# Masks from ScalarE, queries with the other sign, and a new order of the first tile's tables in a paged attention kernel

## The chip, the core and the metric

The kernel runs on one core of a Trainium2 chip. The metric is device time in microseconds (us) for one execution, all of it on the chip. The core has TensorE (PE, matrix products and transposes into PSUM), VectorE (DVE), ScalarE (ACT), GpSimd (POOL) and SyncE (SP, which here only issues transfers). They run side by side and wait for each other through counters (semaphores). Sixteen DMA engines carry out the transfers that SyncE, ScalarE and GpSimd issue.

## What is computed

64 batches of 32 tokens with 512 features go through a residual attention block with a paged cache, then through a small residual block whose weights are picked by session. Of the first block:

```python
q = rmsnorm(x @ Wq.T, q_norm_w); k = rmsnorm(x @ Wk.T, k_norm_w); v = x @ Wv.T   # 32 and 8 heads of 128
pos = cache_seqlens[:, None] + arange(32)          # from 207 to 1675
q, k = rope(q, pos), rope(k, pos)                  # cos and sin of pos / 10000 ** (2 i / 128)
kc, vc = k_cache[block_table], v_cache[block_table]            # 16 pages of 32 keys: L = 512
valid = arange(512) < cache_seqlens[:, None]       # the 32 new keys are always valid
scores = q @ concat(kc, k).T / sqrt(128)           # 4 query heads share a key head
scores = where(valid, scores, -1e30)
o = softmax(scores) @ concat(vc, v)
x = x + o @ Wo.T
```

The second block adds `gelu(x @ W[session] + b[session]) @ W2 + b2` under two masks. The change doesn't touch it.

## The kernel before

**Tiles and passes.** A tile is four batches (4 x 32 = 128 tokens, one to a partition); there are 16 (`NT`). The 8 key heads are taken in pairs, so the program makes four passes over the 16 tiles, 64 tiles in all, numbered T (t within a pass). A tile has eight units u: batch u // 2, key head u % 2 of the pair, with four query heads. After the last pass comes the second block ("L1").

**A unit.** TensorE makes the scores of 544 keys (512 cached, 32 new) in PSUM (`pS`). VectorE adds the mask, scales and reduces in one instruction, L940 (`masked`): `PB = (pS + MASK) * -SCALE` and its smallest value per row, `BIAS`. ScalarE makes `exp(-PB + BIAS)` with a row sum (L738). VectorE divides (L953, L955). TensorE turns the weights (`pPT`, `pPN`), ScalarE and VectorE copy them, and TensorE multiplies with the values (`pO`), whose two fp32 parts are copied out (`OTH` by ScalarE, `OTL` by VectorE). Since products run on split fp32 numbers, each operand has a high part made by a copy on ScalarE and a low part made by a subtraction on VectorE or GpSimd: `XH`/`XL` for x, `QTH`/`QTL` for turned queries, `KN` for turned new keys, `WH`/`WL` and `WOH`/`WOL` for weights, and the cache's keys, which are split once and kept in DRAM as `kd`.

**The mask** (L927, `mask`) is one VectorE instruction for each batch of each tile, 256 in all: `min(RAMP + LENB, 0)`, with `RAMP = -(key + 0.5) * BIG` and `LENB = length * BIG`. It is made in every odd unit for the next batch, in one of two buffers, and covers the 512 cached keys.

**Beside the units** each tile carries the next tile's projection, norm (`squares`, L974 and L978; `normalise`, L985 and L997), rotation (`rope`, on GpSimd, with VectorE's product with the sine) and turning. Even tiles of the first three passes also split one chunk of the next pass's keys (`KIN` to `KOUT`: `kh`, `kl`). Tile t = 1 splits the output weights (`woh`, `wol`), tiles t = 14 and 15 the next pass's projection weights (`wh`, `wl`).

**Order and queues.** Each engine's program is a list written out by hand; a per-unit table (`PROJ`, `OUTP`, `HIGH`, `LOW`, `SLOTS`) says where the side work goes. Key pages (64 KB each, 16 for a batch) are read from `kd` by SyncE for batches 0, 2 and 3 of the next tile, and by ScalarE for batch 1, in units 3 to 7 (`load_k`; L352 reads their places, L356 issues). Values are gathered by GpSimd.

**The start.** SyncE and ScalarE load weights and the first eight key chunks; both parts are stored to `kd` by SyncE (L368), and after all have landed SyncE reads the pages of batches 0, 1 and 2 (`d_kd`). VectorE makes the angles of tile 0 (`angles(0, 1)`), later those of all tiles (`angles(0, NT)`, L1034 to L1043, in the buffers `PTS` and `PN`). ScalarE makes their sines and cosines into `TRIG`, which lies in the value buffers of batches 2 and 3; SyncE stores them to the DRAM table `tabd` (L446). Each tile's part is read back as `TAB` (L387). Tile 0 has its own, made directly.

## Time and profile before

| | us |
|---|---|
| median of three runs (2399.98 to 2407.19) | 2403.85 |
| the profiled execution | 2403.28 |
| its span, first to last instruction | 2401.4 |
| PE busy | 2300.1 (96%) |
| PE weight loads busy | 2066.1 (86%) |
| DVE busy | 1873.7 (78%) |
| ACT busy | 1139.9 (47%) |
| POOL busy | 1118.8 (47%) |

The median and the profiled execution differ by 0.6 us, so the trace may stand for the runs. Busy time counts when an engine has an instruction in work, and a matmul's end is modelled, so 96% doesn't say that TensorE is at its peak. The issue of a DMA isn't in the busy time; it shows as rows of the engine's queue, SPq or ACTq. The mean granted clock of TensorE was 0.989 of full speed. The 16 DMA engines moved 215 GB/s on average.

In a row of a timeline, numbers are the start and the duration in us; "x3" says that three like instructions are merged; in brackets stands how long the engine was idle before and what ended it. A group by line has the count, the busy us, the mean ns of one, and the idle time before.

### The profile page before, as it was taken

The page shows a single profiled execution, that of the slowest core. Times are in us where ns is not written, and L with a number is a line of the kernel's source. Part 1 is how long each engine was busy: PE and PEld are TensorE (multiplying, and loading weights), DVE is VectorE, ACT ScalarE, POOL GpSimd, SP SyncE. Part 2 cuts the span into 40 slices and gives each one's busy share as a digit, 9 for nine tenths or more (in the row PEclk, how much of TensorE's full clock was granted, in tenths as well). Part 3 has the DMA queues.
Part 4 walks back from the last instruction along what each step waited for, and adds up shares of the span by engine and source line. Part 5 has one row for each costly group of instructions (what it writes and reads, how often), then busy time and mean ns, then how long its engine had stood idle before and what let it go on. Part 6 is the DMA issues. An engine that isn't in the chain of part 4 may idle for free.

```text
span 2401.4 us, 59468 instructions
## 1 busy us (share of the span) xinstructions
PE 2300.1 (96%) x15361; PEld 2066.1 (86%) x15361; DVE 1873.7 (78%) x6237; ACT 1139.9 (47%) x2726; POOL 1118.8 (47%) x1335
## 2 busy tenths in 40 slices
PE   3799999999999999999999999999999999999996
PEld 3689999998889999999898999999888999999981
DVE  6587778778788778777878778877878877877767
ACT  3344444444554444444454444444445444444445
POOL 2354445445455445444545444544545544544450
PEclk7899999999999999999999999999999999999999
DMA  7777777778877777777777777777887767767753
GB/s 239 220 217 215 223 211 217 205 218 237 241 228 219 217 213 220 208 223 219 242 228 222 214 222 209 217 206 216 240 235 232 213 203 211 206 198 207 204 163 127
DMA packets 723785, 516.60 MB, mean 215 GB/s; under 512 B 82368, under 2 KB 648784, under 8 KB 723664
## 3 DMA queue, kind: packets, MB, share of 16 engines
q1 hardware_dynamic: 539296, 310.91, 44.7%
q0 software_dynamic: 37408, 134.78, 18.6%
q10 hardware_dynamic: 146960, 69.53, 10.3%
q8 instruction: 48, 0.79, 0.1%
q14 instruction: 73, 0.60, 0.1%
HBM read 475.59 MB, written 39.32 MB: 214 GB/s over the span
## 4 chain that ended last, share of the span: by engine, by line
PE 75%; DVE 10%; SPq 5%; issue 4%; ACT 2%; DMA 2%; ACTq 2%; POOL 0%; DVEq 0%; POOLq 0%
PE pF L1220 29%; PE pO L1312 16%; PE pS L1220 13%; PE pPT L1293 8%; PE pO L1313 4%; SPq L356 3%; DVE PB L940 3%; PE pQ L1265 2%; PE pPN L1294 2%; DVE QU L985 1%; DVE MASK L927 1%; DVE QU L974 1%; ACTq L356 1%; ACT PB L738 1%; SPq L352 1%
## 5 line engine op out<-in xcount | busy, mean ns | idle before, releaser
L738 ACT ACTIVATE PB<-PB,BIAS 128x544 f32<-128x544 f32 x512 | 384.2, 750 | 673.1 <-DVE BIAS L940 672.5
L1312 PEld LDWEIGHTS pO<-PTS,VV 128*128 128x128 f32 x4096 | 525.6, 192 | 85.6 <-DVE OTL L923 54.9
L940 DVE CUSTOM_DVE_ANT_0 PB<-pS,MASK 128x544 f32<-128x544 f32 x512 | 369.8, 722 | 285.5 <-PE pS L1220 276.3
L1312 PE MATMUL pO<-PTS,VV 128*128 128x128 f32 x4096 | 548.1, 277 | 36.7 <-DVE OTL L923 35.6
L604 POOL DMA_INDIRECT VV<-in_vc,IDXC x256 | 267.6, 1045 | 555.3 <-PE pO L1313 356.8
L1220 PE MATMUL pS<-KK,QTH 128*128 128x288 f32 (+1 forms) x2048 | 457.0, 312 | 2.1 <-POOL KK L618 1.2
L625 POOL TENSOR_TENSOR RSTD<-RV,EXPO 128x4 f32<-128x4 f32 (+1 forms) x192 | 181.8, 947 | 456.0 <-DVE RV L978 456.0
L1293 PE MATMUL pPT<-IDENT,PB 128*128 128x128 f32 x2048 | 334.6, 286 | 2.7 <-DVE PB L955 2.4
L637 POOL TENSOR_TENSOR QU<-QU,TAB 128x512 f32<-128x512 f32 (+1 forms) x192 | 266.8, 1390 | 143.1 <-DVE QU L985 135.2
L1220 PE MATMUL pF<-WH,XH 128*128 128x512 f32 x768 | 315.1, 410 | 17.8 <-DVE WL L923 13.7
L1220 PEld LDWEIGHTS pS<-KK,QTH 128*128 128x128 f32 x2048 | 322.2, 191 | 3.0 <-issue 2.8
L1220 PE MATMUL pF<-WH,XL 128*128 128x512 f32 x768 | 315.1, 410 | 0.0
L955 DVE TENSOR_SCALAR PB<-PB,RS 128x544 f32<-128x544 f32 x512 | 299.6, 585 | 18.1
L1220 PE MATMUL pF<-WL,XH 128*128 128x512 f32 x768 | 308.5, 402 | 0.0
L1220 PE MATMUL pS<-KK,QTL 128*128 128x288 f32 (+1 forms) x1024 | 298.3, 291 | 0.0
L722 ACT ACTIVATE PTS<-pPT 128x512 f32<-128x512 f32 x512 | 296.3, 579 | 0.3 <-PE pPN L1294 0.3
L1293 PEld LDWEIGHTS pPT<-IDENT,PB 128*128 128x128 f32 x2048 | 288.0, 209 | 5.6 <-DVE PB L955 4.6
L722 ACT ACTIVATE OTH<-pO 128x128 fp32r<-128x128 f32 x512 | 140.8, 275 | 235.1 <-PE pO L1313 183.0
L1220 PE MATMUL pF<-WOH,OTH 128*128 128x512 f32 x512 | 213.6, 417 | 0.7 <-DVE OTL L923 0.7
L1220 PE MATMUL pF<-WOL,OTH 128*128 128x512 f32 x512 | 207.5, 405 | 0.0
L1220 PE MATMUL pF<-WOH,OTL 128*128 128x512 f32 x512 | 202.7, 396 | 0.0
L1313 PE MATMUL pO<-PN,VN 128*128 128x128 f32 x1024 | 198.7, 276 | 0.0
(109 smaller groups left out, 3847.2 us busy)
## 6 DMA issues: line engine op xcount, KB each, us to landing
KK<-kd SPq DMA_DIRECT2D x3088, 64.0 KB
KK<-kd ACTq DMA_DIRECT2D x1008, 64.0 KB
accd<-ACC SPq DMA_DIRECT2D x64, 256.0 KB, 3.4
XR<-in_xT SPq DMA_DIRECT2D x63, 256.0 KB
kd<-KOUT SPq DMA_DIRECT2D x25, 512.0 KB, 3.3
ACC<-accd SPq DMA_DIRECT2D x48, 256.0 KB
STAGE<-in_wqkv SPq DMA_DIRECT2D x13, 512.0 KB
KIN<-in_kT SPq DMA_DIRECT2D x25, 256.0 KB, 3.8
```

The source lines that it names most:

```text
L356: e.dma_start(KK[:, b, lo + i, :, :, :].rearrange("p h l k -> p (h l k)").bitcast(U8), kd_bytes[bass.ds(at, PAGE_BYTES)].rearrange("(d n) ...
L604: nc.gpsimd.indirect_dma_start(out=VV[:, b, :, :].rearrange("p k c -> p (k c)"), out_offset=None, in_=vc, in_offset=bass.IndirectOffsetOnA ...
L625: nc.gpsimd.tensor_tensor(RSTD[:, h0:h0 + n], RV[:, h0:h0 + n], EXPO[:, 0:n], ALU.pow).then_inc(g_rstd, 1)
L637: nc.gpsimd.tensor_tensor(u, by_half(QN[:, cols], n), c, ALU.mult).then_inc(g_u, 1)
L722: return nc.scalar.activation(dst, src, ACT.Copy, **kw)
L738: nc.scalar.activation(PB[:, u % 2, :], PB[:, u % 2, :], ACT.Exp, bias=BIAS[:, u:u + 1], scale=-1.0, accum_out=RSUM[:, u:u + 1]).then_inc( ...
L940: nc.vector.tensor_tensor_reduce(out=PB[:, u % 2, :], in0=pSC, in1=MASK[:, u // 2 % 2, :], scale=-SCALE, scalar=3e38, op0=ALU.add, op1=ALU ...
L955: nc.vector.tensor_scalar(PB[:, u % 2, :], PB[:, u % 2, :], RS[:, u:u + 1], None, ALU.mult).then_inc(v_norm, 1)
L1220: last = mm(dst, a, b, start=(i == 0), stop=(i == total - 1))
L1293: turn(pPT[:, k * P:(k + 1) * P], PB4[:, u % 2, k, :], IDENT[:, :])
L1312: mm(pO[:, 0:P], VV[:, b, k, hk * D:(hk + 1) * D], PTS[:, u % 2, k, :], start=(k == 0), stop=False)
L1313: mm(pO[:, 0:P], VN[:, par, hk * D:(hk + 1) * D], PN[:, u, :], start=False, stop=True).then_inc(t_pv, 1)
```

## The change

1. **Masks.** VectorE's `mask` goes. ScalarE makes `Relu(-RAMP + LENB)` with `LENB = -length * BIG` as its bias column: the same numbers with the other sign. It stands behind the copy of the turned weights in unit 0 (for batch 1), 2 (batch 2), 5 (batch 3) and 6 (batch 0 of the next tile), by `MASK_AT`.
2. **Sign.** The norm weights of the queries are multiplied by -1 once, so queries and scores come with the other sign, and L940 scales by `SCALE` instead of `-SCALE`.
3. **Angles in two halves.** The first eight tiles' angles are made at the very start in place of tile 0's alone, and their sines on ScalarE ahead of the first projections' copies. The second half follows the second turned queries on VectorE, while key pages load. Stores to `tabd` are halved likewise, the first ahead of the key pages.
4. **Pages and table.** The second half of batch 0's pages is issued by ScalarE. SyncE reads the table of tile 1 right behind the second store, after both halves have landed, ahead of batch 2's pages; the read behind batch 3's pages goes for tile 0. The first x split of tile 1 (`xl(1)`) is now VectorE's last work before tile 0.

SyncE's program from the first key pages, before (`KK` are the pages, `STAGE` the output weights, `SESS` small tables):

```order
L352 TENSOR_LOAD PLACE [waits d_kd,v_place]
L356 DMA KK<-kd 128x512 x16
L352 TENSOR_LOAD PLACE
L356 DMA KK<-kd 128x512 x16
L352 TENSOR_LOAD PLACE
L356 DMA KK<-kd 128x512 x16
L446 DMA tabd<-VV 128x16x64 [waits a_sin] x2
L391 DMA STAGE<-in_wo 128x1024 [waits v_wl]
L450 DMA SESS<-in_sess_b 64x1
L452 DMA SESSC<-in_sess_c 32x16 x4
L352 TENSOR_LOAD PLACE [waits d_tabs1,d_tabs0]
L356 DMA KK<-kd 128x512 x8
```

and now, from the first store of the angle tables (`tabd`):

```order
L443 DMA tabd<-VV 128x8x64 [waits a_sin] x2
L338 DMA XR<-in_xT 128x512 [waits v_xl]
L353 TENSOR_LOAD PLACE [waits d_kd,v_place]
L357 DMA KK<-kd 128x512 x8
L353 TENSOR_LOAD PLACE
L357 DMA KK<-kd 128x512 x16
L443 DMA tabd<-VV 128x8x64 [waits a_sin] x2
L388 DMA TAB<-tabd 128x128 [waits g_rope,d_tabs1,d_tabs0]
L353 TENSOR_LOAD PLACE
L357 DMA KK<-kd 128x512 x16
L392 DMA STAGE<-in_wo 128x1024 [waits v_wl]
```

The store of all tables stood behind three batches of pages. Now one half stands ahead of them and one behind batch 1's, with the table's read and its wait for both stores behind it, then batch 2. Eight pages of batch 0 have gone.

ScalarE's program in units 5 and 6 of tile 0, before:

```order
L738 ACTIVATE PB,RSUM<-PB,BIAS 128x544 [waits v_max]
L722 ACTIVATE PTS<-pPT 128x512 [waits t_pt]
L352 TENSOR_LOAD PLACE
L356 DMA KK<-kd 128x512 x3
L722 ACTIVATE KN<-pQ 128x256 [waits g_new,t_qt]
L722 ACTIVATE OTH<-pO 128x4x32 [waits t_pv]
L738 ACTIVATE PB,RSUM<-PB,BIAS 128x544 [waits v_max]
L722 ACTIVATE PTS<-pPT 128x512 [waits t_pt]
```

and now:

```order
L759 ACTIVATE PB,RSUM<-PB,BIAS 128x544 [waits v_max]
L736 ACTIVATE PTS<-pPT 128x512 [waits t_pt]
L748 ACTIVATE MASK<-RAMP,LENB 128x512
L353 TENSOR_LOAD PLACE
L357 DMA KK<-kd 128x512 x3
L736 ACTIVATE KN<-pQ 128x256 [waits g_new,t_qt]
L736 ACTIVATE OTH<-pO 128x4x32 [waits t_pv]
L759 ACTIVATE PB,RSUM<-PB,BIAS 128x544 [waits v_max]
L736 ACTIVATE PTS<-pPT 128x512 [waits t_pt]
L748 ACTIVATE MASK<-RAMP,LENB 128x512
L353 TENSOR_LOAD PLACE
L357 DMA KK<-kd 128x512 x3
```

A mask stands between each copy of turned weights (`PTS`) and the three page reads (`KK`) with the turned keys or queries behind them.

VectorE's program up to tile 0's first masked scores, before, from the last instruction of the angles (`PN<-PTS`):

```order
L1043 SCALAR_TENSOR_TENSOR PN<-PTS 128x1024
L923 TENSOR_TENSOR KN<-pQ,KN 128x256
L985 SCALAR_TENSOR_TENSOR QU<-QU,RSTD,NW 128x128 x4
L997 TENSOR_TENSOR QU<-QU,TAB 128x512
L923 TENSOR_TENSOR QTL0<-pQ,QTH0 128x4x4x32
L923 TENSOR_TENSOR XL<-XR,XH 128x512
L1090 MEMSET PN 128x1024
L923 TENSOR_TENSOR QTL0<-pQ,QTH0 128x4x4x32
L940 ISA PB,BIAS<-pS,MASK 128x544
```

and now, from the third part's product with the sine, up to the last instruction ahead of those scores:

```order
L1035 TENSOR_TENSOR QU<-QU,TAB 128x512
L966 TENSOR_TENSOR QTL0<-pQ,QTH0 128x4x4x32
L1072 TENSOR_TENSOR PTS<-ACC 128x512
L1075 TENSOR_SCALAR PN<-PTS 128x512
L1076 TENSOR_SCALAR PN<-PN 128x512
L1077 TENSOR_SCALAR PN<-PN 128x512
L1079 SCALAR_TENSOR_TENSOR PTS<-PN,PTS 128x512 x3
L1080 TENSOR_SCALAR PTS<-PTS 128x512
L1081 SCALAR_TENSOR_TENSOR PN<-PTS 128x512
L1130 MEMSET PN 128x1024
L966 TENSOR_TENSOR QTL0<-pQ,QTH0 128x4x4x32
L966 TENSOR_TENSOR XL<-XR,XH 128x512
```

The angles stood ahead of the third part's norm (`QU<-QU,RSTD,NW`); now a half of them stands behind it and behind the first turned queries (`QTL0`), and `XL` has moved to the end.

The diff, without the semaphores' names:

```diff
--- before.py
+++ after.py
@@ -29,6 +29,7 @@
 CHUNK = 8
 CHUNKS = PAGES // CHUNK
 AHEAD = CHUNKS
+MASK_AT = {0: 1, 2: 2, 5: 3, 6: 0}
 UN = 2 * BT
 SCALE = 1.0 / float(np.sqrt(D))
 EPS = 1e-6
...
@@ -433,25 +434,37 @@
                 sp.wait_ge(v_kl, k + 1)
                 store_k(sp, k, kout(k))
+            def trig_out(n):
+                ts = slice(n * (NT // 2), (n + 1) * (NT // 2))
+                for i in range(2):
+                    sp.wait_ge(a_sin, 3 + 2 * n + i)
+                    sp.dma_start(tabd[ts, :, 1 - i, :].rearrange("t p f -> p t f"),
+                                 TRIG[:, i, ts.start * HALF:ts.stop * HALF].rearrange("p (t f) -> p t f", f=HALF))\
+                        .then_inc(d_tabs[i], 16)
+            trig_out(0)
             sp.wait_ge(v_xl, 1)
             load_x(sp, 1)
             sp.wait_ge(v_place, NP)
             sp.wait_ge(d_kd, CHUNKS * 16)
-            for b in range(BT - 1):
-                load_k(sp, 0, 0, b, 0, NPP)
+            load_k(sp, 0, 0, 0, 0, NPP // 2)
+            load_k(sp, 0, 0, 1, 0, NPP)
+            trig_out(1)
             for i in range(2):
-                sp.wait_ge(a_sin, 3 + i)
-                sp.dma_start(tabd[:, :, 1 - i, :].rearrange("t p f -> p t f"),
-                             TRIG[:, i, :].rearrange("p (t f) -> p t f", f=HALF)).then_inc(d_tabs[i], 16)
+                sp.wait_ge(d_tabs[i], 32)
+            sp.wait_ge(g_rope, 3)
+            load_tab(1)
+            sp.sem_inc(s_step, 1)
+            load_k(sp, 0, 0, 2, 0, NPP)
             sp.wait_ge(v_wl, 5)
             load_wo(0, 0)
             sp.dma_start(SESS[:, :], sess_b, allow_slow_non_contiguous=True).then_inc(e_sess, 16)
             for b in range(BT):
                 sp.dma_start(SESSC[b * S:(b + 1) * S, :], sess_c[b, :].partition_broadcast(S)).then_inc(e_sess, 16)
-            for i in range(2):
-                sp.wait_ge(d_tabs[i], 16)
             def keys(p, T, t, b, lo=0, hi=NPP):
...
@@ -488,8 +501,9 @@
                     load_wo_kin(p, 5)
                 if ahead or nxt:
-                    sp.wait_ge(g_rope, T * 3 + 3)
-                    load_tab(t + 1 if ahead else 0)
+                    if known(T) != 0:
+                        sp.wait_ge(g_rope, T * 3 + 3)
+                        load_tab(t + 1 if ahead else 0)
                     if ahead >= 2 or nxt:
                         sp.wait_ge(v_xl, T + 2)
...
@@ -598,7 +612,7 @@
                 pool.wait_ge(t_pv, done(T, 2 * b + 1))
                 if b >= 2 and known(T) == 0:
-                    pool.wait_ge(d_tabs[b - 2], 16)
+                    pool.wait_ge(d_tabs[b - 2], 32)
                 pool.sem_inc(g_step, 1)
                 nc.gpsimd.indirect_dma_start(
...
@@ -727,6 +741,13 @@
                 copy(o_turned(OTH, u % UN, par if u >= 0 else 1 - par),
                      pO[:, 0:P].rearrange("p (h s) -> p h s", h=REP)).then_inc(a_oth, 1)
+            def mask(t, b):
+                nc.scalar.activation(MASK[:, b % 2, 0:L], RAMP[:, :], ACT.Relu, bias=LENB[:, bass.ds(t * BT + b, 1)], scale=-1.0)\
+                    .then_inc(a_mask, 1)
             def pt(T, u):
                 act.wait_ge(t_pt, done(T, u))
...
@@ -807,20 +828,36 @@
             for k in (4, 5):
                 first_wh(k)
+            def trig(t0):
+                cols = slice(t0 * HALF, (t0 + NT // 2) * HALF)
+                nc.scalar.activation(TRIG[:, 0, cols], ANG[:, cols], ACT.Sin).then_inc(a_sin, 1)
+                nc.scalar.activation(TRIG[:, 1, cols], TURNS[:, cols], ACT.Sin, bias=HALF_PI[:, 0:1], scale=-1.0)\
+                    .then_inc(a_sin, 1)
             act.wait_ge(v_angle, 1)
             nc.scalar.activation(TAB[:, 1, :], ANG[:, 0:HALF], ACT.Sin).then_inc(a_sin, 1)
             nc.scalar.activation(TAB[:, 0, :], TURNS[:, 0:HALF], ACT.Sin, bias=HALF_PI[:, 0:1], scale=-1.0).then_inc(a_sin, 1)
+            act.wait_ge(v_kl, CHUNKS)
+            trig(0)
             for j in range(3):
                 projected(0, j, 0, start=True)
+            act.wait_ge(d_cst, D_CST * 16)
+            act.wait_ge(v_len, 1)
+            mask(0, 0)
             qth(0, 0, 0)
+            qth(0, 1, 0)
+            act.wait_ge(v_place, NP)
+            act.wait_ge(d_kd, CHUNKS * 16)
+            act.sem_inc(a_step, 1)
+            load_k(act, 0, 0, 0, NPP // 2, NPP)
             act.wait_ge(v_angle, 2)
-            nc.scalar.activation(TRIG[:, 0, :], ANG, ACT.Sin).then_inc(a_sin, 1)
-            nc.scalar.activation(TRIG[:, 1, :], TURNS, ACT.Sin, bias=HALF_PI[:, 0:1], scale=-1.0)\
-                .then_inc(a_sin, 1)
-            qth(0, 1, 0)
+            trig(NT // 2)
+            qth(0, 2, 0)
             xh(1)
-            qth(0, 2, 0)
             def tile(p, T, t, par, ahead, nxt, c):
                 first = known(T) == 0
...
@@ -832,6 +869,12 @@
                         qth(T, 2, par)
                     if not (first and u < 1):
                         pt(T, u - 1)
+                    if u in MASK_AT:
+                        b = MASK_AT[u]
+                        if b:
+                            mask(t, b)
+                        elif ahead or nxt:
+                            mask(t + 1 if ahead else 0, 0)
                     if u == 7 and (ahead >= 2 or nxt):
                         xh(T + 2)
                     if u >= 3 and (ahead or nxt):
...
@@ -922,11 +965,6 @@
                 return nc.vector.tensor_tensor(dst, a, hi.bitcast(F32), ALU.subtract)
-            def mask(T, t, b):
-                nc.vector.tensor_scalar(MASK[:, b % 2, 0:L], RAMP[:, :], LENB[:, bass.ds(t * BT + b, 1)], 0.0,
-                                        ALU.add, ALU.min).then_inc(v_mask, 1)
             def rows(p, t, par):
                 nc.vector.tensor_scalar(IDXC[:, par, :], IDX[:, bass.ds(t * BT, BT)],
                                         PAIR[:, bass.ds(p, 1)], None, ALU.add).then_inc(v_idx, 1)
...
@@ -934,10 +972,10 @@
             def masked(T, u):
                 dve.wait_ge(t_s, done(T, u))
-                dve.wait_ge(v_mask, T * BT + (u // 2 + 1))
+                dve.wait_ge(a_mask, T * BT + (u // 2 + 1))
                 dve.sem_inc(v_step, 1)
-                nc.vector.tensor_tensor_reduce(out=PB[:, u % 2, :], in0=pSC, in1=MASK[:, u // 2 % 2, :], scale=-SCALE, scalar=3e38, op0=ALU.add, op1=ALU.min,
+                nc.vector.tensor_tensor_reduce(out=PB[:, u % 2, :], in0=pSC, in1=MASK[:, u // 2 % 2, :], scale=SCALE, scalar=3e38, op0=ALU.add, op1=ALU.min,
                                                accum_out=BIAS[:, u:u + 1]).then_inc(v_max, 1)
             def otl(T, u, par):
...
@@ -1053,42 +1091,45 @@
             link(nc.vector.tensor_copy(TOK[:, :], SMALL[:, HALF:HALF + 1]))
             link(nc.vector.tensor_copy(PAIR[:, :], SMALL[:, HALF + 1:]))
             link(nc.vector.tensor_scalar(LENP, LENI, TOK[:, 0:1], None, ALU.add))
-            angles(0, 1)
+            angles(0, NT // 2)
             dve.wait_ge(d_page, 16)
             for p in range(NP):
                 nc.vector.tensor_scalar(PLACE[:, p * NPP:(p + 1) * NPP], PAGE[:, :], float(PAGE_BYTES),
                                         float(p * PAGES * PAGE_BYTES), ALU.mult, ALU.add).then_inc(v_place, 1)
+            xl(0)
+            for k in range(4):
+                first_wl(k)
             dve.wait_ge(d_idx, D_IDX * 16)
             link(nc.vector.tensor_scalar(IDX[:, :], IDX[:, :], float(SUB), PAIR[:, NP:NP + 1], ALU.mult, ALU.add))
             rows(0, 0, 0)
-            link(nc.vector.tensor_scalar(LENB[:, :], LENBI, BIG, None, ALU.mult))
-            xl(0)
-            for k in range(4):
-                first_wl(k)
+            nc.vector.tensor_scalar(LENB[:, :], LENBI, -BIG, None, ALU.mult).then_inc(v_len, 1)
             for k in range(CHUNKS):
                 first_kl(k)
             for k in range(4, PIECES):
                 first_wl(k)
             dve.wait_ge(d_cst, D_CST * 16)
-            mask(0, 0, 0)
+            link(nc.vector.tensor_scalar(NW[:, 0, :], NW[:, 0, :], -1.0, None, ALU.mult))
             squares(0, 0)
             squares(0, 1)
             normalise(0, 0)
+            normalise(0, 1)
             squares(0, 2)
-            normalise(0, 1)
-            angles(0, NT)
             qtl(0, 0, 0)
             normalise(0, 2)
             qtl(0, 1, 0)
-            xl(1)
-            dve.wait_ge(a_sin, 4)
+            angles(NT // 2, NT // 2)
+            dve.wait_ge(a_sin, 6)
             link(nc.vector.memset(PN[:, :, :], 0.0))
             qtl(0, 2, 0)
+            xl(1)
             def tile(p, T, t, par, ahead, nxt, c):
                 first = known(T) == 0
...
@@ -1098,11 +1139,6 @@
                         otl(T, u - 3, par)
                     if not (first and u < 1):
                         pn(T, u - 1)
-                    if u % 2:
-                        if ahead or u < UN - 1:
-                            mask(T, t, u // 2 + 1)
-                        elif nxt:
-                            mask(T + 1, 0, 0)
                     norm(T, u)
                     if u == 0 and not first:
                         qtl(T, 2, par)
```

## Rows read from the trace of the kernel before

**Rows 1.** The page's chain that ended last, share of the span by engine.

```profile
PE 75%; DVE 10%; SPq 5%; issue 4%; ACT 2%; DMA 2%; ACTq 2%; POOL 0%; DVEq 0%; POOLq 0%
```

**Rows 2.** VectorE's timeline, tiles' first L940: start, us, engine, line, operation, out<-in, count, idle before.

```profile
54.30 0.72 DVE L940 CUSTOM_DVE_ANT_0 PB<-pS,MASK 128x544 f32<-128x544 f32 x1 [1.01 <-PE pS L1220]
...
103.32 0.72 DVE L940 CUSTOM_DVE_ANT_0 PB<-pS,MASK 128x544 f32<-128x544 f32 x1 [1.53 <-PE pS L1220]
...
140.95 0.72 DVE L940 CUSTOM_DVE_ANT_0 PB<-pS,MASK 128x544 f32<-128x544 f32 x1
...
281.33 0.72 DVE L940 CUSTOM_DVE_ANT_0 PB<-pS,MASK 128x544 f32<-128x544 f32 x1 [0.16 <-issue]
...
316.62 0.72 DVE L940 CUSTOM_DVE_ANT_0 PB<-pS,MASK 128x544 f32<-128x544 f32 x1
...
562.02 0.72 DVE L940 CUSTOM_DVE_ANT_0 PB<-pS,MASK 128x544 f32<-128x544 f32 x1
...
637.56 0.72 DVE L940 CUSTOM_DVE_ANT_0 PB<-pS,MASK 128x544 f32<-128x544 f32 x1
...
1851.87 0.72 DVE L940 CUSTOM_DVE_ANT_0 PB<-pS,MASK 128x544 f32<-128x544 f32 x1
...
2304.93 0.72 DVE L940 CUSTOM_DVE_ANT_0 PB<-pS,MASK 128x544 f32<-128x544 f32 x1 [0.92 <-PE pS L1220]
```

**Rows 3.** Groups by line and by tile: busy us and mean, then ns min/median/max.

```profile
L927 DVE TENSOR_SCALAR MASK<-RAMP,LENB 128x512 f32<-128x512 f32 x256 | 161.1, 629 | 6.2
...
L927 DVE TENSOR_SCALAR MASK<-RAMP,LENB x256: 465/487/1323, 24.4 to 2324.7; 128x512 f32<-128x512 f32 x128
...
L955 DVE TENSOR_SCALAR PB<-PB,RS x512: 502/504/2259, 56.1 to 2333.5; 128x544 f32<-128x544 f32 x171
```

**Rows 4.** ScalarE's groups by line: busy us, mean ns, idle us before and its releaser.

```profile
L738 ACT ACTIVATE PB<-PB,BIAS 128x544 f32<-128x544 f32 x512 | 384.2, 750 | 673.1 <-DVE BIAS L940 672.5
```

**Rows 5.** Timeline, units 6 and 7 of an undisturbed tile: ScalarE, its queue (ACTq), VectorE.

```profile
1949.90 1.36 ACTq L356 DMA_DIRECT2D KK<-kd  x3
...
1951.30 0.60 ACT L722 ACTIVATE QTH<-pQ 128x512 fp32r<-128x512 f32 x1 [0.97 <-PE pQ L1265]
...
1952.36 0.68 DVE L923 TENSOR_TENSOR QTL<-pQ,QTH 128x512 fp32r<-128x512 f32 x1
...
1954.94 0.62 ACT L722 ACTIVATE XH<-XR 128x512 fp32r<-128x512 f32 x1
...
1955.22 0.88 ACTq L356 DMA_DIRECT2D KK<-kd  x2
```

**Rows 6.** VectorE's timeline, unit 5 of tile 1.

```profile
130.51 0.42 DVE L923 TENSOR_TENSOR KN<-pQ,KN 128x256 fp32r<-128x256 f32 x1 [0.40 <-ACT KN L722]
```

**Rows 7.** VectorE's timeline, units 5 and 6 of tile 14.

```profile
586.10 0.84 DVE L927 TENSOR_SCALAR MASK<-RAMP,LENB 128x512 f32<-128x512 f32 x1
...
596.69 0.69 DVE L923 TENSOR_TENSOR QTL<-pQ,QTH 128x512 fp32r<-128x512 f32 x1 [1.20 <-ACT QTH L722]
```

**Rows 8.** Timeline of the start: VectorE, ScalarE, SyncE's queue (SPq), GpSimd.

```profile
34.38 2.28 DVE L1034 TENSOR_TENSOR PTS<-ACC 128x1024 f32<-128x1024 f32 x1
...
36.81 25.93 SPq L356 DMA_DIRECT2D KK<-kd  x48
...
44.19 1.23 DVE L1043 SCALAR_TENSOR_TENSOR PN<-PTS 128x1024 f32<-128x1024 f32 x1
...
46.47 1.13 ACT L819 ACTIVATE VV<-PN,HALF_PI 128x1024 f32<-128x1024 f32 x1
...
62.80 1.57 SPq L446 DMA_DIRECT2D tabd<-VV  x2
...
70.41 0.96 POOL L604 DMA_INDIRECT VV<-in_vc,IDXC  x1 [1.41 <-DMA tabd<-VV]
...
71.01 8.02 SPq L356 DMA_DIRECT2D KK<-kd  x16
...
81.26 0.97 DVE L997 TENSOR_TENSOR QU<-QU,TAB 128x256 f32<-128x256 f32 x1 [8.46 <-DMA TAB<-tabd]
```


## What the change is expected to do

> **What bounds the kernel now.** I read the chain of waits first. It is TensorE (PE) for 75% of the span and VectorE (DVE) for 10% [rows 1]. So the loop is a TensorE loop that VectorE holds up here and there, and the question is where. I then listed the first L940 of each tile, since one such row every eight gives a tile's length [rows 2]. Between 1851.87 and 2304.93 lie 13 tiles of 34.85 us each. There VectorE has slack, so 34.85 is what TensorE needs. Tiles 1 to 62 take 2304.93 - 103.32 = 2201.6 us, and 62 x 34.85 = 2160.7, so at most 40.9 us can come back in them. They lie unevenly: a tile that also splits a key chunk (281.33 to 316.62) is 0.44 over, and there are 18 like it, each with a partner 0 to 0.2 over, 8.7 us in all. The second tile of a pass is over by 2.8 (103.32 to 140.95), four times, 12.3 in all (one by 4.4). The last two of a pass together are over by 75.54 - 69.70 = 5.8, three times, 19.4 in all. The rest is 0.5. Tile 0 takes 49.02, so 14.2 over, and begins only at 54.30. What follows 2304.93 (96.5 us) isn't touched: VectorE's three masks there stand where it waits for scores.
>
> **Masks leave VectorE.** 255 of 256 removed instructions are in the tiles, 161.1 us with a mean of 629 ns, but a median of 487 and a longest of 1323 [rows 3]. Nearly all of that lies beside TensorE and gives nothing. It counts only where VectorE runs without a gap:
> - Key-chunk tiles: one or two masks of at least 0.47 stand in a stretch that is 0.44 over. All comes back: -8.7 (at worst half, -4).
> - Last two tiles of a pass: the mask of 586.10 takes 0.84 and a later one is the longest row, 1.32 [rows 3, 7]. The first shortens the way to the key chunk's split and so SyncE's (SP's) next loads. The second lies in the last unit, whose work for TensorE is smallest, so I count 0.9 of it. Between them VectorE waits 1.20 for a turned query from ScalarE (596.69), which is behind its DMAs; there the new ScalarE work costs about 0.3. Two shorter masks in the last tile give about 0.7. -0.84 + 0.3 - 0.9 - 0.7 = -2.1 each, -6.3 for three (0 to -12).
> - Second tile of a pass: just ahead of its stall VectorE already waits 0.40 for ScalarE's KN [rows 6]. A mask less only makes this wait longer, and the long unit behind it has no mask. I take 0 for the four (+2 to -5).
>
> One rule would shrink the second item. The row shows the same instruction at 465 ns and at 1323, and its neighbour L955 at 502 and at 2259 [rows 3]. The Trainium skill (SBUF — State Buffer, Who interferes with whom) says that VectorE and GpSimd share a port pair as an exclusive lock, so one is blocked until the other's instruction ends. By it part of a long mask's time is waiting that L955 would inherit, and the item would give nearer -3 than -6.3, 2379.6 in all, still inside the forecast's own range below. The spread of the rows agrees with the rule.
>
> **Masks go to ScalarE (ACT).** No row shows a Relu. The nearest are the Exp with a bias column, 128x544 at 750 ns [rows 4], and XH, 128x512 without one, 0.62 [rows 5]. I take 0.72, of which 0.6 is added where instructions overlap: 256 x 0.72 = 184 us of ScalarE's time. It waits 673.1 us in front of its Exp, 1.3 each [rows 4], so masks in units 0 and 2 cost nothing. In units 5 and 6 three DMA issues and then the turned queries are queued behind the mask. At 1951.30 QTH starts as the issues (1949.90 + 1.36) end, it ends at 1951.90, and QTL starts at 1952.36: slack 0.46 less a hand-over of 0.05 to 0.2 [rows 5]. In unit 7 XH already stands at that place, and its two DMAs go out at 1955.22, 0.28 after its start at 1954.94 and ahead of its end. So an instruction there delays issues by 0.2 to 0.3, which fits. Cost 0. No table of functions is added: the loop has Copy, Exp and now Relu, and the order shows no load there.
>
> The Trainium skill (ScalarE: Activation LUTs, Rules for kernel authors) says the opposite of this change: Relu belongs on VectorE. Its What ACT_TABLE_LOAD costs gives 280 + 0.833 x 512 = 707 ns with a bias column, an estimate that the Exp row supports and that leaves my 0.72 as it is. The rule compares durations; the chain says that VectorE's time is what is short, so I follow the trace.
>
> **Query sign.** One 128x128 multiply of the norm weights at the start, about 0.2, hidden while ScalarE has the first PSUM copies. The reduction keeps its form.
>
> **Start.** Now VectorE makes all 16 tiles' angles from 34.38 to 45.42 (44.19 + 1.23), 11.0 us, with the third part's normalisation, its rotation on GpSimd, the second turned queries and PN's memset queued behind; the first masked scores come at 54.30 [rows 2, 8]. After: half the angles (5.5) are made before the weights' low parts, where VectorE waits for transfers anyway. ScalarE's half sines (about 0.6 each, from 1.13 for a whole) stand ahead of its first PSUM copies and put them back 1.2. Then normalisation and queries until about 38.8, half angles 5.5, half sines 1.2, memset 0.9, QTL 0.7, XL 0.7: first masked scores at 48. TensorE's first projections wait for that XL, as they don't now, so unit 1 gains about 5, not 6.3.
>
> **Table of tile 1.** It is issued at about 79.1, behind the last key page (71.01 + 8.02), and VectorE waits 8.46 for it until 81.26 [rows 8], in a tile 14.2 over. Ahead of batch 2's pages it is there by 57. What is late next is the keys: SyncE issues without rest. 48 keys take 25.93 (0.54 each), the angle stores 1.57, other loads run to 71.01, 16 keys 8.02, to 79.03. After: 8 keys go to ScalarE (-4.3). New is a wait in the middle of SyncE's queue for both stores to land: GpSimd saw them land at 70.41, 6 us after 64.37; for half the bytes I take 4 (3 to 6). It leads batches 2 and 3's pages, the wo load and the next tile's pages. The old wait (0.7) goes, the table adds 0.4. Last keys issued at 79.03 - 4.3 + 4 - 0.7 + 0.4 = 78.4, landed by 80.5, scores of unit 6 masked by 82. Two units at the pace after 81.26 (22.1 us for four and a half, 4.9) give tile 1 its start at 91.8, against 103.32: -11.5. If keys were no limit it would be 48 + 36.6 = 84.6 (-18.7); with the landing at its longest, and the same keys behind, about 97 (-6), and -4 if ScalarE's eight key loads come late as well. I take -12, since the wo load should wait less than now with half the stores ahead of it.
>
> **Sum.** -12 - 8.7 - 6.3 + 0 + 0 = -27. The profiled execution is 2403.3 (span 2401.4), its median runs 2403.85, so both bases agree: 2403.3 - 27 = 2376.3.
>
> **Rivals.**
> 1. *SyncE eats the start*: the new landing wait and the pages behind it leave -4 there, and half of the loop's gain is inherited by neighbours, -8: 2391. For it: SyncE's key issues have no gap from 36.81 [rows 8]. Against: eight of them leave it. Chance 0.20, with 2386 to 2396.
> 2. *All comes back*: start -18.7, key-chunk tiles -8.7, the last pairs -12, the second tiles -5: 2359. For it: VectorE is dense in all of them. Against: the waits for ScalarE [rows 6, 7]. Chance 0.12.
> 3. *Slower, ScalarE's queue holds the turned queries*: if the DMA issues behind unit 6's mask start only when it ends, QTH goes from 1951.30 to about 1952.4, its end to 1953.0, and QTL is 0.7 late in each of 62 tiles: +43, less 12 at the start: 2434. It decides once a mask delays QTH by more than 0.4. Against it is XH's row in unit 7. Chance 0.06.
> 4. *Within 0.3%* (7 us, about what a measurement here tells apart): port waits move on and the landing wait takes the start's gain. Chance 0.07.
>
> My forecast, 2364 to 2386, has 0.55. The range leaves out 2 in 10: 2361 to 2394. Faster 0.87, same 0.07, slower 0.06.
>
> **What would show it.** Right: L940's first row near 48 and tile 1's near 91; no wait for the table in unit 3, but one of TensorE for keys before units 4 and 6; key-chunk tiles at 34.9; a Relu of about 0.72; tile lengths of 34.85 in the last pass; the second tiles still over by more than 2. Wrong: last-pass tiles over 35, QTL waiting for QTH in every tile, or tile 1 starting after 98.

## The result, and the profile after

| | before | after |
|---|---|---|
| median of six runs, us | 2402.41 | 2388.05 |
| lowest and highest | 2399.98 to 2407.19 | 2386.62 to 2391.27 |
| profiled execution (span) | 2403.28 (2401.4) | 2386.95 (2385.1) |

The ratio is 0.9942, with a 95% interval of 0.9929 to 0.9954. The change gains 14.4 us. The time is inside the predicted range (2361 to 2394) and the sign is the likeliest one, but it is 2 us above the forecast's own range (2364 to 2386): a gain of 27 us was worked out and half of it came. In the two profiled executions the spans differ by 16.3 us, and this is what can be laid out by place.

The page's chain of waits of the changed kernel, to be held against [rows 1]:

```profile
PE 85%; DVE 5%; SPq 4%; issue 2%; ACT 2%; ACTq 1%; DMA 1%; POOL 0%; DVEq 0%; POOLq 0%
```

VectorE's share has halved, from 10% to 5%. SyncE's (SPq) is 4% after 5%, on a chain that is shorter by 16 us. Now VectorE's timeline, the first masked scores (L978, which was L940) of some tiles, as in [rows 2]:

```profile
48.55 0.72 DVE L978 CUSTOM_DVE_ANT_0 PB<-pS,MASK 128x544 f32<-128x544 f32 x1
...
93.73 0.72 DVE L978 CUSTOM_DVE_ANT_0 PB<-pS,MASK 128x544 f32<-128x544 f32 x1 [1.25 <-PE pS L1256]
...
132.47 0.72 DVE L978 CUSTOM_DVE_ANT_0 PB<-pS,MASK 128x544 f32<-128x544 f32 x1
...
272.44 0.72 DVE L978 CUSTOM_DVE_ANT_0 PB<-pS,MASK 128x544 f32<-128x544 f32 x1 [0.26 <-PE pS L1256]
...
307.50 0.72 DVE L978 CUSTOM_DVE_ANT_0 PB<-pS,MASK 128x544 f32<-128x544 f32 x1
...
551.78 0.73 DVE L978 CUSTOM_DVE_ANT_0 PB<-pS,MASK 128x544 f32<-128x544 f32 x1 [0.17 <-PE pS L1256]
...
627.97 0.72 DVE L978 CUSTOM_DVE_ANT_0 PB<-pS,MASK 128x544 f32<-128x544 f32 x1
...
1835.63 0.72 DVE L978 CUSTOM_DVE_ANT_0 PB<-pS,MASK 128x544 f32<-128x544 f32 x1
...
2288.78 0.72 DVE L978 CUSTOM_DVE_ANT_0 PB<-pS,MASK 128x544 f32<-128x544 f32 x1 [1.13 <-PE pS L1256]
```

The first scores come at 48.55 instead of 54.30, tile 1 begins at 93.73 instead of 103.32. A tile of the last pass still takes (2288.78 - 1835.63) / 13 = 34.86. A tile that splits a chunk of keys (272.44 to 307.50) is 0.21 above that, where it was 0.44. But tiles 14 and 15 of the first pass take 627.97 - 551.78 = 76.2, where they took 75.5. With such rows for all tiles, the excess over 34.85 us (what a tile takes beyond it), in us:

| | before | after | change | predicted |
|---|---|---|---|---|
| start of tile 1 | 103.32 | 93.73 | -9.6 | -12 |
| 18 key-chunk tiles and their 18 partners | 8.7 | 2.9 | -5.8 | -8.7 |
| last two tiles of a pass, 3 pairs | 19.4 | 19.3 | -0.1 | -6.3 |
| second tile of a pass, 4 | 12.3 | 12.0 | -0.3 | 0 |
| all others of tiles 1 to 62 | 0.5 | 0.15 | -0.3 | 0 |
| after 2288.78 | 96.5 | 96.35 | -0.2 | 0 |
| sum | | | -16.3 | -27 |

Such a sum has its own spread from trace to trace. In the nine kernels of this document that leave the last pairs' programs alone but for the masks, these have 18.6 to 21.6 us of excess; so a change below 3 us can't be read from one pair of traces, and one of 6.3 would be seen.

Three things are to be explained: why the last pairs gave nothing, why the key-chunk tiles gave two thirds, and what holds the start.

**The start.** The changed kernel's timeline in tile 0, SyncE's queue, ScalarE, VectorE and TensorE:

```profile
66.87 8.19 SPq L357 DMA_DIRECT2D KK<-kd  x16
75.11 0.42 SPq L338 DMA_DIRECT2D XR<-in_xT  x1
75.59 0.42 SPq L518 DMA_DIRECT2D KIN<-in_kT  x1
...
78.55 0.63 ACT L736 ACTIVATE KOUT<-KIN 128x512 fp32r<-128x512 f32 x1 [9.72 <-DMA KIN<-in_kT]
...
79.86 0.29 DVE L966 TENSOR_TENSOR OTL<-pO,OTH 128x128 fp32r<-128x128 f32 x1 [8.37 <-ACT OTH L736]
...
84.27 0.72 DVE L978 CUSTOM_DVE_ANT_0 PB<-pS,MASK 128x544 f32<-128x544 f32 x1 [1.00 <-PE pS L1256]
...
80.21 2.07 PE L1348 MATMUL pO<-PTS,VV 128*128 128x128 f32 x8 [9.48 <-DVE OTL L966]
```

The wait of 8.46 us for the table [rows 8] is gone. In its place ScalarE waits 9.72 us for the next key chunk, `KIN`, which SyncE issues at 75.59, behind the 16 pages of batch 3. The exp of unit 5 and the copy of the values' product are queued behind this wait, VectorE waits 8.37 for the latter, TensorE 9.48 for VectorE. Before, ScalarE came to this chunk only at 85.29, after the wait for the table, and it had landed.

**The masks.** The changed kernel's instructions by tile (ns min/median/max, first and last start), and the same of the kernel before for the key chunk:

```profile
L748 ACT ACTIVATE MASK<-RAMP,LENB x256: 707/710/732, 30.8 to 2309.2; 128x512 f32<-128x512 f32 x128
...
L966 DVE TENSOR_TENSOR KOUT<-KIN,KOUT x25: 678/1220/1786, 81.2 to 1788.2; 128x512 fp32r<-128x512 f32 x25
```

```profile
L923 DVE TENSOR_TENSOR KOUT<-KIN,KOUT x25: 678/679/1792, 89.9 to 1804.6; 128x512 fp32r<-128x512 f32 x25
```

Groups by line (busy us, mean ns, idle before), after and then before:

```profile
L993 DVE TENSOR_SCALAR PB<-PB,RS 128x544 f32<-128x544 f32 x512 | 273.8, 535 | 17.9
...
L1012 DVE CUSTOM_DVE_ANT_0 QU<-QU 128x128 f32<-128x128 f32 x640 | 175.3, 324 | 2.1 <-ACT VN L736 2.0
```

```profile
L955 DVE TENSOR_SCALAR PB<-PB,RS 128x544 f32<-128x544 f32 x512 | 299.6, 585 | 18.1
...
L974 DVE CUSTOM_DVE_ANT_0 QU<-QU 128x128 f32<-128x128 f32 x640 | 150.6, 285 | 4.1 <-ACT QU L722 3.4 <-ACT VN L722 0.5
```

The Relu takes 0.71 us each time. VectorE loses 161.1 us of masks [rows 3], but is busy only 130.3 us less (1873.7 to 1743.4). Some neighbours have become longer: the chunk's subtraction `KOUT` has a median of 1.22 us after 0.68, the squares (L974, now L1012) have 24.7 us more. One has become shorter: the multiplication by the reciprocal (L955, now L993), by 25.8. All three are the same instructions on the same data as before.

What runs on GpSimd (POOL) beside them tells them apart. The same place in tile 4, after and then before:

```profile
226.46 0.99 POOL L657 TENSOR_TENSOR QU<-QU 128x256 f32<-128x256 f32 x1
226.78 1.22 DVE L966 TENSOR_TENSOR KOUT<-KIN,KOUT 128x512 fp32r<-128x512 f32 x1
```

```profile
234.25 0.74 POOL L642 TENSOR_TENSOR QU<-QU 128x256 f32<-128x256 f32 x1
234.28 0.99 DVE L927 TENSOR_SCALAR MASK<-RAMP,LENB 128x512 f32<-128x512 f32 x1
...
234.94 0.92 POOL L643 TENSOR_TENSOR QU<-QU 128x256 f32<-128x256 f32 x1
...
236.08 0.68 DVE L923 TENSOR_TENSOR KOUT<-KIN,KOUT 128x512 fp32r<-128x512 f32 x1
```

Before, the mask stood beside the last steps of GpSimd's rotation (L642 and L643, now L656 and L657) and took 0.99 us, and the subtraction came after them; now it stands beside the last one itself. It is so in all tiles. Of the 25 subtractions of the changed kernel, the 18 beside L657 take 1.22 us, the three beside a weight split (L661) 1.78, and the four with nothing on GpSimd beside them 0.68; before, 22 had nothing beside them and took 0.68. Of the masks before, the 110 beside L642 and L643 have a median of 0.98, the 123 beside nothing 0.47. In the changed kernel 38 squares stand beside L657 alone and take 0.82 each, where they take 0.28 beside nothing. Not every instruction there is long: L993 takes 0.50 to 0.63 beside L657 in most of its cases.

**Tile 14.** Unit 6 of the first pass's tile 14: SyncE's queue, ScalarE with its queue, and VectorE, to be held against [rows 7]:

```profile
579.71 0.38 SPq L347 DMA_DIRECT2D STAGE<-in_wqkv  x1
...
582.84 0.71 ACT L748 ACTIVATE MASK<-RAMP,LENB 128x512 f32<-128x512 f32 x1
583.75 2.12 ACTq L357 DMA_DIRECT2D KK<-kd  x3
585.91 1.15 ACT L736 ACTIVATE WH<-STAGE 128x512 fp32r<-128x512 f32 x2 [2.35 <-issue]
586.96 0.57 ACT L736 ACTIVATE QTH<-pQ 128x512 fp32r<-128x512 f32 x1
...
587.57 0.69 DVE L966 TENSOR_TENSOR QTL<-pQ,QTH 128x512 fp32r<-128x512 f32 x1 [2.60 <-ACT QTH L736]
```

The register loads of page places, by their line (ns min/median/max):

```profile
L353 SPq TENSOR_LOAD <-PLACE x320: 521/547/3082, 35.4 to 2289.3; - x160
L353 ACTq TENSOR_LOAD <-PLACE x316: 313/721/2028, 36.3 to 2286.0; - x158
```

VectorE waits 2.60 us for the turned queries, where it waited 1.20. On ScalarE they are behind two weight splits, these behind three key issues that end at 585.87, and these begin only at 583.75, 0.2 us after the mask's end (583.55). Is it the mask that holds them, or the register load of their places? The latter takes 0.72 us as a rule and up to 2.03; here it is that longest one, from 581.63, ahead of the mask's start, to 583.65.

### The profile page after: what moved, and what is told of

Same layout as the page of the kernel before. It is cut to its first block, busy times and chain, and to the rows that moved or that the text cites. A ratio compares the mean times of both kernels' runs of the same rounds, so it can differ in the third digit from the quotient of the medians.

```text
span 2385.1 us, 59477 instructions
## 1 busy us (share of the span) xinstructions
PE 2294.8 (96%) x15361; PEld 2067.9 (87%) x15361; DVE 1743.4 (73%) x5982; ACT 1287.4 (54%) x2984; POOL 1102.3 (46%) x1335
## 3 DMA queue, kind: packets, MB, share of 16 engines
q10 hardware_dynamic: 148112, 70.06, 10.5%
## 4 chain that ended last, share of the span: by engine, by line
PE 85%; DVE 5%; SPq 4%; issue 2%; ACT 2%; ACTq 1%; DMA 1%; POOL 0%; DVEq 0%; POOLq 0%
PE pF L1256 33%; PE pO L1348 18%; PE pS L1256 15%; PE pPT L1329 9%; PE pO L1349 4%; PE pQ L1301 3%; SPq L357 2%; PE pPN L1330 2%; DVE PB L978 1%; ACT PB L759 1%; ACTq L357 1%; DVE QU L1023 1%; SPq L353 0%; DVE QU L1012 0%; SPq L369 0%
## 5 line engine op out<-in xcount | busy, mean ns | idle before, releaser
L978 DVE CUSTOM_DVE_ANT_0 PB<-pS,MASK 128x544 f32<-128x544 f32 x512 | 369.8, 722 | 304.3 <-PE pS L1256 300.1
L1348 PEld LDWEIGHTS pO<-PTS,VV 128*128 128x128 f32 x4096 | 526.3, 192 | 75.1 <-DVE OTL L966 44.1
L993 DVE TENSOR_SCALAR PB<-PB,RS 128x544 f32<-128x544 f32 x512 | 273.8, 535 | 17.9
L991 DVE RECIPROCAL RS<-RSUM 128x1 f32<-128x1 f32 x512 | 84.2, 164 | 215.7 <-ACT PB L759 215.0
```

The costliest lines, as they stand in the source:

```text
L978: nc.vector.tensor_tensor_reduce(out=PB[:, u % 2, :], in0=pSC, in1=MASK[:, u // 2 % 2, :], scale=SCALE, scalar=3e38, op0=ALU.add, op1=ALU.min,
L991: nc.vector.reciprocal(RS[:, u:u + 1], RSUM[:, u:u + 1]).then_inc(v_rs, 1)
L993: nc.vector.tensor_scalar(PB[:, u % 2, :], PB[:, u % 2, :], RS[:, u:u + 1], None, ALU.mult).then_inc(v_norm, 1)
L1348: mm(pO[:, 0:P], VV[:, b, k, hk * D:(hk + 1) * D], PTS[:, u % 2, k, :], start=(k == 0), stop=False)
```

## The experiments

Each kernel ran beside the kernel before, with 4 to 11 timed runs each. The medians of the kernel before in the three groups of runs were 2402.69 (e1 to e4), 2401.11 (e5 to e8) and 2402.61 (e9 to e11), and 2404.26 beside e12.

### e1 and e2: one half of the change each

e1 has the changed kernel's start with the masks of before; e2 the start of before with ScalarE's masks and the sign:

```diff
 # e1, against the changed kernel
-                    if u in MASK_AT:
-                        ...
+                    if u % 2:                      # on VectorE
+                        mask(T, t, u // 2 + 1)
 # e2, against the kernel before: the same the other way round
```

> The changed start (angles in two halves, table of tile 1 ahead of batch 2's pages, part of batch 0's pages issued by ScalarE) with VectorE's masks and the old sign of the queries. Theory A (the two parts add up): first masked scores near 48.5 us and tile 1 starting near 93.7 as in the changed kernel, so 9.6 us less than before, about 2393; the excess of tiles 1 to 62 over 34.85 stays near 40.9. Rival B (the masks in tile 0 make the long stall of its unit 5, since they stand in ScalarE's queue): unit 5 of tile 0 is much shorter than 13.5 us here and tile 1 starts before 92, about 2390.

Measured: 2395.9 us, ratio 0.9969 (0.9958 to 0.9980), so -6.8 us. In its trace the first scores come at 48.42 and tile 1 begins at 92.53; unit 5 of tile 0 takes 13.1 us after 13.5. So the long stall of the start isn't the masks' doing: rival B falls. The time is 3 us above the expected 2393; of that, 2 us show in the trace as excess of tiles 1 to 62 (42.9 after 40.9).

> The start of before with ScalarE's masks and the turned sign. Theory A (the two parts add up): the excess of tiles 1 to 62 falls from 40.9 to about 34.4 us, nearly all in the even tiles that split a chunk of keys (7.2 to about 2.9 each three tiles and more), and the time is 6 to 7 us below before, about 2396. The last tiles of a pair (14 and 15) give back what they gain: tile 14 stays near or above its 15.5. Rival B (ScalarE's extra 0.72 us four times a tile costs something in every tile): the last pass, which has no key chunk, is longer than 34.85 per tile and the gain is below 3 us.

Measured: 2394.29 us, ratio 0.9964 (0.9953 to 0.9974), so -8.4 us. In its trace the key-chunk tiles and partners have 2.6 us of excess, the last pass stays at 34.86, the last pairs have 21.5 (the profiled execution, 2398.03, is this kernel's slowest of eight). The two halves give 6.8 + 8.4 = 15.2 us, together the change gave 14.4: they add up within what the medians can tell.

The subtraction of the key chunk answers for its length: its mean is 0.81 us in e1, as before, and 1.20 in e2, as after. It is thus the masks' absence, not the start, that makes it longer.

### e8: no masks in the loop

ScalarE only gives the signal; both buffers are made once at the start, so later batches use wrong lengths.

```diff
-                    if u in MASK_AT:
-                        b = MASK_AT[u]
-                        if b:
-                            mask(t, b)
-                        elif ahead or nxt:
-                            mask(t + 1 if ahead else 0, 0)
+                    if u in MASK_AT and (MASK_AT[u] or ahead or nxt):
+                        act.sem_inc(a_mask, 1)
```

> The changed kernel without the masks of the loop: both mask buffers are made once and ScalarE only gives the signal, so later tiles use masks of other batches' lengths. It shows what 252 masks cost on ScalarE. Theory A (they lie in ScalarE's idle time): the last pass stays at 34.85 per tile, the key-chunk tiles fall from 2.85 us of excess to 1 to 3, tile 0's stall stays since it waits for a transfer, and the time is within 2 us of 2388. Rival B (the masks cost something in the tiles that split chunks and weights): the excess of tiles 1 to 62 falls by more than 4 us and the time to 2384 or less.

Measured: 2391.68 us (2386.30 to 2393.09), ratio 0.9959 (0.9946 to 0.9972), against 0.9942 for the changed kernel: not faster at all. In the trace, which is of its shortest run, tiles 1 to 62 have 34.9 us of excess (34.4 with the masks), the key-chunk tiles and partners 2.4, the last pairs 19.0. The 182 us of masks on ScalarE cost nothing that these runs can measure. And the chunk's subtraction still takes 1.20 us on the mean: neither its length nor what is left in those tiles is the doing of ScalarE's masks.

### e3: the mask of unit 6 behind the turned queries

```diff
-                    if u in MASK_AT:
+                    if u in MASK_AT and u != 6:
                         ...
                         for j in thirds("turn", u):
                             qth(T + 1, j, 1 - par)
+                    if u == 6 and (ahead or nxt):
+                        mask(t + 1 if ahead else 0, 0)
```

> The changed kernel with ScalarE's mask of unit 6 (batch 0 of the next tile) moved from ahead of the turned queries to the end of that unit. Theory A (in tile 14 ScalarE is held by its register load of page places, which ends some 4 us after SyncE issued the weights' load): VectorE's subtraction of the turned queries in unit 6 of tile 14 still waits 2.3 to 2.7 us, tile 14 keeps an excess near 17.0, and the time is within 1 us of 2388. Rival B (the mask itself delays the turned queries there): that wait falls by about 0.7 us in each of three pairs, and the time by about 2 us. The residue of the key-chunk tiles (4.9 us in unit 6) would fall too under B.

Measured: 2389.74 us (2387.97 to 2390.94), ratio 0.9949 (0.9935 to 0.9962). VectorE's wait in unit 6 of the three tiles 14 is 1.75, 1.75 and 2.29 us; it was 2.60, 1.76 and 2.11. One of three falls as B has it, two don't, and the pairs keep 19.4 us. The mask isn't what holds the pair. e8 says the same more strongly: without any mask in the loop VectorE waits 3.09, 1.77 and 1.83 us there.

### e7: the register load behind the turned queries

```diff
-                        load_k(act, p1, t1, 1, lo, hi)
+                        late = ahead == 1 and nxt and u == 6
+                        if not late:
+                            load_k(act, p1, t1, 1, lo, hi)
                         ...
                         for j in thirds("turn", u):
                             qth(T + 1, j, 1 - par)
+                        if ahead == 1 and nxt and u == 6:
+                            load_k(act, p1, t1, 1, lo, hi)
```

> The changed kernel with ScalarE's register load and three key issues in unit 6 of tile 14 moved from ahead of the weights' splits and the turned queries to the end of that unit. Theory A (the register load, which ends 4 us after SyncE's weight load was issued, holds the turned queries): VectorE's wait for them in unit 6 of tile 14 falls from 1.8 to 2.6 us to below 1, unit 6 from 6.9 us to about 5.5, but if the pair is bounded by SyncE's weight loads, unit 7 and tile 15 give most of it back and the three pairs stay at 17 to 19.3 us. Rival B (the pair's time is unit 6's wait): the pairs fall by 1.4 us each, 4 us in all, and the time to 2384.

Measured: 2387.92 us (2386.72 to 2388.42), ratio 0.9944 (0.9931 to 0.9956). The wait falls to 0.42, 1.16 and 0.67 us and unit 6 to 5.1, 5.9 and 5.4. In its new place the register load takes 0.73 us. So ScalarE's register load with its three issues is what held the turned queries. But tile 15 has 6.4 us of excess over the three passes, after 2.3, and the pairs keep 19.7. What is gained in unit 6 is given back within one tile: something behind it has a time of its own.

### e6: two weight loads earlier in SyncE's queue

What that is shows in the changed kernel's chain of waits, at the end of the second pass's tile 14 and the start of tile 15 (start us, us, what):

```profile
1143.93 3.19 POOL WL L661 x2
...
1147.20 0.38 SPq L347
...
1148.19 2.77 SPq L353
1151.05 0.35 SPq L357
...
1160.10 0.36 SPq L347
...
1165.82 4.39 DMA STAGE<-in_wqkv
```

The chain runs along SyncE's queue (the rows between these are nearly all SPq L357, 24 key issues): GpSimd's split of the weights, SyncE's next weight load (1147.20), 2.77 us for the places of batch 2's pages, 16 key issues, two weight loads (from 1160.10), eight key issues, the next weight load, its 4.39 us of transfer. The rotation by which SyncE may issue the loads of 1160.10 was over at 1155.10. e6 puts these two in the middle of the sixteen, and the later one ahead of the eight:

```diff
+                if ahead == 0 and nxt:
+                    for k in (4, 5):
+                        split(sp, p + 1, k)
+                    load_units(sp, p + 1, 9, 2, STAGE[:, :, :], d_w[3])
                 keys(p, T, t, 3, 0, NPP // 2)
                 ...
-                    keys(p1, T + 1, t1, 2)
+                    keys(p1, T + 1, t1, 2, 0, NPP // 2 if ahead == 1 and nxt else NPP)
                 ...
                     load_units(sp, p + 1, 8, 1, place(8).unsqueeze(1), d_w[2])
+                    keys(p1, T + 1, t1, 2, NPP // 2, NPP)
```

> The changed kernel with two loads of the next pass's weights moved in SyncE's order: in tile 14 units 7 and 8 go out in the middle of batch 2's 16 key issues instead of behind them, in tile 15 units 9 and 10 ahead of batch 3's first eight. Theory A (the pair 14 and 15 is bounded by the chain of these weight loads on SyncE, so what the masks free there is given back as a wait for weights): the excess of the pairs falls from 19.3 us over the three to 13 to 16, ScalarE's waits for QU<-in_wqkv and STAGE<-in_wqkv in tile 15 (2.2 and 1.4 us) go, and the time falls by 3 to 6 us, to 2382 to 2385. Rival B (the waits are off the path, or the keys that now go out later hold tile 15 or tile 0 of the next pass instead): the pairs stay at 19 to 20 us and the time within 1 us of 2388.

Measured: 2388.35 us (2384.23 to 2391.18), ratio 0.9946 (0.9933 to 0.9960). In the trace it is as A has it: ScalarE no longer waits for weights in tile 15, and the pairs have 15.8 us, below all kernels that leave them alone (18.6 to 21.6), the three tiles 15 together being only 0.3 over 34.85 now. The medians don't show the 3.5 us, and A's 2382 to 2385 is missed: this kernel's runs spread over 7 us, and in the profiled one tile 2 began 1.4 us later than in the changed kernel (133.91). By itself e6 shows the mechanism and no gain in time.

### e9: both

> The changed kernel with both edits of the pair 14 and 15: SyncE's weight loads of e6 and ScalarE's late register load of e7. In e6 the three pairs fell from 19.3 to 15.8 us of excess, all of it in tile 15; in e7 unit 6 of tile 14 fell by 1.4 us each and tile 15 gave it back (19.7). Theory A (two bounds in series, SyncE's weight loads behind ScalarE's register load): together the pairs fall to 10 to 13 us, and the time to 2380 to 2384. Rival B (a third bound holds the pair, as unit 5's 7.0 us already shows): the pairs stay at 14 to 16 us, the time within 1 us of e6.

Measured: 2379.91 us (2377.74 to 2381.47), ratio 0.9906 (0.9890 to 0.9921), 8 us faster than the change. The first masked scores of tiles 14 and 15 and of the next pass:

```profile
551.16 0.72 DVE L983 CUSTOM_DVE_ANT_0 PB<-pS,MASK 128x544 f32<-128x544 f32 x1 [0.18 <-PE pS L1261]
...
589.80 0.71 DVE L983 CUSTOM_DVE_ANT_0 PB<-pS,MASK 128x544 f32<-128x544 f32 x1
...
624.30 0.72 DVE L983 CUSTOM_DVE_ANT_0 PB<-pS,MASK 128x544 f32<-128x544 f32 x1
```

The pair takes 624.30 - 551.16 = 73.1 us after 76.2. The three pairs have 10.5 us of excess after 19.3; tile 15 is now shorter than 34.85 (34.50 here). Alone, e7 gave nothing (19.7 us of excess) and e6 3.5 us in the trace (15.8), neither of them anything in the medians; together they gave 8.8 us in the trace and 8.1 in the medians. So the pair had two bounds one behind the other, ScalarE's register load in tile 14 and SyncE's weight loads behind the key issues in tiles 14 and 15, and VectorE's masks were neither. Of the 10.5 us that are left, 7 lie in unit 5 of the three tiles 14 (6.9 to 7.0 us each, 4.6 in the last pass); no run tried what holds it.

### e11: the table read late again

```diff
-            for i in range(2):
-                sp.wait_ge(d_tabs[i], 32)
-            sp.wait_ge(g_rope, 3)
-            load_tab(1)
             ...                                   # and in tile(), behind batch 3's pages, for T == 0 too:
+                        sp.wait_ge(g_rope, T * 3 + 3)
+                        load_tab(t + 1 if ahead else 0)
```

> The changed kernel with the read of the table for tile 1 put back behind batch 3's pages (the halves of the table still go out early). Theory A (the table's place is a term of its own, as the kernel before's 8.46 us wait for it at 81.26 suggests): the wait of 7 to 9 us for TAB comes back at tile 0's thirds, at 77 to 85 us. Since tile 0 is held at the same time by the key chunk that ScalarE waits for (79.9 to 84.3), the two overlap, and tile 1 starts 0 to 3 us later than 93.7; the time is 2388 to 2391. Rival B (the table's early read carries the start's second half, 4 to 6 us of it): tile 1 starts at 98 or later and the time is above 2392.

Measured: 2390.2 us (2388.01 to 2391.66), ratio 0.9945 (0.9931 to 0.9958). VectorE waits for the table again, until 75.43:

```profile
75.43 0.97 DVE L1032 TENSOR_TENSOR QU<-QU,TAB 128x256 f32<-128x256 f32 x1 [9.80 <-DMA TAB<-tabd]
```

Tile 1 begins at 95.32, 1.6 us later than in the changed kernel, but tile 2 at 132.78, where the kernels with the changed start and tile 1's loads as they were lie between 131.9 and 133.9. So the table's early read, by which the prediction had the start's second half, is worth 1.6 us at tile 1 and nothing that these traces can tell at tile 2, as long as the key chunk comes as late as it does. The edit isn't clean, though: without the wait for the stores and the read in the middle, SyncE issues the key chunk at 74.19 instead of 75.59, so up to 1.4 us of the table's worth may be hidden by that.

### e4: the key chunk ahead of batch 3's pages

```diff
+                if c is not None and par == 0 and known(T) == 0:
+                    sp.dma_start(KIN[:, :], kT[bass.ds(c, 1)]...)
                 keys(p, T, t, 3, 0, NPP // 2)
```

> The changed kernel with the load of the next key chunk in tile 0 issued by SyncE ahead of batch 3's pages instead of behind them (66.9 instead of 75.6 us). Theory A (in tile 0 ScalarE's split of that chunk waits 9.7 us for it and holds the exp of unit 5): ScalarE's wait falls to below 2 us, unit 5 of tile 0 from 13.5 to about 6 us, tile 1 starts 4 to 7 us earlier (87 to 90) and the time falls by as much, to 2381 to 2384. Rival B (batch 3's pages, issued a little later and landed near 77, come to hold unit 6 as the chunk did): unit 5 shortens but unit 6 grows by nearly as much, and the time falls by less than 2 us.

Measured: 2389.94 us (2389.80 to 2391.94), ratio 0.9948 (0.9934 to 0.9961): no gain. ScalarE's wait for the chunk is gone (0.9 us), unit 5 of tile 0 falls from 13.5 to 8.6 us, and tile 1 begins at 89.08. TensorE's first product of unit 6 starts at 78.16, after 4.31 us of idleness, when the last page of batch 3 has landed (78.1). That is the bound that the prediction had put at 80.5. But tile 1 has 9.6 us of excess after 3.9, and tile 2 begins no earlier than in the changed kernel (133.56 and 132.47). SyncE's queue and ScalarE in tile 1:

```profile
89.61 14.34 SPq L357 DMA_DIRECT2D KK<-kd  x24
104.15 0.34 SPq L392 DMA_DIRECT2D STAGE<-in_wo  x1
...
107.83 0.63 ACT L736 ACTIVATE WOH<-STAGE 128x512 fp32r<-128x512 f32 x1 [6.96 <-DMA STAGE<-in_wo]
```

The output weights 3 and 4 stand behind 24 key issues. These begin at 89.61 here and at 89.28 in the changed kernel, although tile 1 begins 4.6 us earlier, and take 14.3 us (13.5 there). In the changed kernel the weights are issued at 102.99 and waited for by 1.4 us; there the late start of tile 1 hides them.

### e5 and e10: tile 1's loads out from behind the key issues

e5 is e4 with the load of output weights 3 and 4 ahead of batch 3's first eight pages; e10 has weight 5 and the next table between the two eights as well:

```diff
+                if known(t) == 1:
+                    wo_split(sp, p, 1, s_step)
+                    load_wo(p, 3)                  # e5, e10
                 keys(p, T, t, 3, 0, NPP // 2)
+                if known(t) == 1:
+                    wo_split(sp, p, 2, s_step)
+                    load_wo_kin(p, 5)              # e10
+                    load_tab(t + 1)                # e10
                 keys(p, T, t, 3, NPP // 2, NPP)
```

> As e4 (the key chunk of tile 0 loaded ahead of batch 3's pages), and in tile 1 of each pass the load of output weights 3 and 4 is issued by SyncE ahead of the first half of batch 3's pages instead of behind it. In e4 tile 1 began 4.6 us earlier than in the changed kernel and gave 6 us back in its unit 3, where ScalarE waited 7.0 us for that load, which SyncE had issued at 104.15 behind 24 key issues. Theory A (SyncE's queue is what takes the start's gain back): the load goes out about 5 us earlier, unit 3 of tile 1 falls from 11.6 us to 5 to 8, and the time is 2383 to 2386. Rival B (the pages of batch 3, now later, or the next load in the queue hold tile 1 as long): tile 1 stays near 44 us and the time near 2390.

Measured: 2399.09 us (2397.36 to 2402.08), ratio 0.9991 (0.9982 to 1.0000): the change's whole gain is lost. The wait for `STAGE` is 1.7 us now, but ScalarE waits for the next in the queue:

```profile
98.40 0.34 SPq L392 DMA_DIRECT2D STAGE<-in_wo  x1
99.47 9.57 SPq L357 DMA_DIRECT2D KK<-kd  x16
109.23 0.34 SPq L395 DMA_DIRECT2D KIN<-in_wo  x1
...
112.05 0.63 ACT L736 ACTIVATE WOH<-KIN 128x512 fp32r<-128x512 f32 x1 [6.03 <-DMA KIN<-in_wo]
```

Output weight 5 is behind 16 key issues instead of eight, in all four passes: tiles 1, 17, 33 and 49 have 27.7 us of excess after 12.0. Rival B was right for tile 1 (43.6 us; the next load in the queue holds it), and neither theory had the other three passes, where my edit put eight more key issues ahead of weight 5.

> As e5, and in tile 1 of each pass output weight 5 and the table for tile 2 too are issued between the two halves of batch 3's pages instead of behind both. In e5 the wait of 7.0 us for STAGE<-in_wo went and one of 6.0 us for KIN<-in_wo, issued at 109.23 behind 16 more key issues, took its place; tiles 17, 33 and 49 lost 2.6 to 4.7 us to the same. Theory A (whatever stands behind the key issues in SyncE's queue is what tile 1 waits for): unit 3 of tile 1 falls to 5 to 7 us, tiles 17, 33 and 49 are back near 2.6 us of excess or below, and the time is 2382 to 2386. Rival B (the pages of batch 3 become the wait, in unit 6 of tile 1): unit 3 shortens, unit 6 grows, and the time stays above 2387.

Measured: 2384.87 us (2383.03 to 2387.10), ratio 0.9922 (0.9908 to 0.9935), 3.2 us below the change, whose interval (0.9929 to 0.9954) it just overlaps, so the gain in time is likely and not certain; the profiled run is its slowest, with 21.6 us in the last pairs. Tile 1 begins at 90.18 and tile 2 at 130.29 (132.47), tiles 17, 33 and 49 have 2.8 each. The pages of batch 3, the rival, don't become the wait: unit 6 of tile 1 stays at 6.7.

### e12: all four edits

> The edits of e9 (pair 14 and 15) and of e10 (tile 0's key chunk, tile 1's loads) together in the changed kernel. Theory A (they hold different tiles and add up): tile 1 starts near 90 us and tile 2 near 130.3, the pairs keep 10 to 12 us of excess, and the time is 2375 to 2379 us, 8 us from e9 and 3 from e10 below the 2388 of the changed kernel. Rival B (what e10 frees at the start is given back later in the first pass, as its span of 2385.3 against a median of 2384.9 leaves open): the time is within 1 us of e9's 2379.9.

Measured: 2376.69 us (2374.57 to 2378.13), ratio 0.9889 (0.9873 to 0.9906). Tile 1 begins at 89.75, tile 2 at 128.47, the pairs have 10.7 us of excess. Against e9's (0.9890 to 0.9921) the interval overlaps, but its traced start of tile 2 is 3.4 us earlier and its median 3.2 us lower. The edits add up as far as that tells, and this kernel has the lowest median of all: 26.7 us below the kernel before by the ratio (0.0111 x 2404), 11 below the change. That it lies on the predicted 2376.3 says nothing for the prediction: it needed four edits that the prediction did not have.

## Why the prediction was half right

**TensorE's loop, 34.85 us a tile with slack on VectorE.** Right: 34.86 after.

**Masks on ScalarE cost nothing.** Right, and shown by e8. The Relu took 0.71 us for 0.72 expected. In a last-pass tile of the changed kernel:

```profile
1934.03 0.71 ACT L748 ACTIVATE MASK<-RAMP,LENB 128x512 f32<-128x512 f32 x1
1934.32 0.82 ACTq L357 DMA_DIRECT2D KK<-kd  x2
1935.19 0.60 ACT L736 ACTIVATE QTH<-pQ 128x512 fp32r<-128x512 f32 x1 [0.45 <-issue]
...
1936.08 0.68 DVE L966 TENSOR_TENSOR QTL<-pQ,QTH 128x512 fp32r<-128x512 f32 x1
```

The issues go out at 1934.32, while the mask runs (to 1934.74), and VectorE does not wait for the queries: rival 3 doesn't happen.

**Key-chunk tiles, "All comes back: -8.7".** Wrong in size: -5.8. The masks went, and the chunk's subtraction in the same 18 tiles became 0.54 us longer (0.68 to 1.22; over all 25 the mean goes from 0.81 to 1.20, in e2 and e8 as after, and not in e1). The step that failed took a mask's duration for VectorE's gain. The Trainium skill's rule that I set against the second item alone (SBUF — State Buffer, Who interferes with whom: VectorE and GpSimd hold a shared port pair exclusively, so one is blocked until the other's instruction ends) would have been right for the first: by it the waiting goes on to the instruction that now stands there. The rows agree with it, 24.7 us more in the squares and 9.7 in the 25 chunk subtractions (30.0 after 20.3) beside 25.8 less in L993. The runs show that the durations move with the masks, and the traces that the subtraction is long in the tiles where it stands beside GpSimd's rotation or weight split, and only there; that it is the port which does it was not tried apart, and neither was whether the longer subtraction is what keeps the 2.9 us in these tiles.

**Last two tiles of a pass, -6.3.** Wrong: 0. The prediction added up the time of four masks on VectorE. It named the wait for a turned query behind ScalarE's DMAs (596.69) and priced it at 0.3, but did not ask what these DMAs and, in tile 15, SyncE's weight loads waited for. e7, e6 and e9 show these two bounds: taking away ScalarE's alone gives nothing, SyncE's alone 3.5 us in the trace, both 8.8.

**Second tiles, 0.** Right: -0.3. e4 and e10 show that tile 1's excess hangs on the loads behind the key issues: with tile 1 beginning at 89 to 90 it is 9.6 us with them there and 5.3 with them moved.

**Start, -12.** The first half was right: 48.55 for 48. The second was 2 us too good. "What is late next is the keys", masked by 82, was wrong about which transfer: it was the key chunk, behind these keys in the same queue, that ScalarE waited for, and unit 6 was masked at 84.27. With it out of the way (e4) the keys are next, landed at 78.1 for 80.5 and masked at 80.08. I had followed SyncE's queue to the last page that TensorE needs and left out the loads for ScalarE that it issues after it. The table's own share, which the sum took as the means of the second half, is 1.6 us at tile 1 and none at tile 2 (e11, with its reservation), since the chunk comes late anyway. The issue of batch 3's last key page ended at 75.1, where the sum had 78.4.

**Rivals.** The measured 2388.05 lies in the stretch given to rival 1 (2386 to 2396), "SyncE eats the start" and half of the loop's gain inherited by neighbours, -8 where -6.5 was measured. The second half of it is what happened in the key-chunk tiles. The first is not: the start kept 9.6 of 12, and the landing wait in the middle of SyncE's queue, which was to be the reason, did no such harm: the key issues behind it begin at 54.65, and at 53.16 in e11, which doesn't have it. SyncE's queue was the reason elsewhere, in tiles 14 and 15. That the time lies in the stated range is owed to the range's width and not to the sum: by the traces the pairs fell short by 6.2 us, the key-chunk tiles by 2.9 and the start by 2.4.

## What to carry to other kernels

When an instruction leaves an engine, its duration is not the gain: look at who is queued behind it, since waiting that was inside it moves on to the next (here a neighbour's 0.68 us became 1.22). Where a stretch is over its floor, follow the chain of waits through it and not the list of what was removed; here it ran along a queue of page loads, each 0.4 to 0.6 us to issue, with the one load that mattered behind 16 or 24 of them. Of two bounds in series each can look harmless when it is removed alone (e6 and e7 gained nothing in their medians, e9 gained 8 us), and an order in such a queue is changed for all that stands in it (e5).

## What the runs showed of the hardware

- Reading page places into registers (`TENSOR_LOAD`, L353) takes 0.55 us on SyncE and 0.72 on ScalarE at the median, but up to 3.08 and 2.03. In the first pass's tile 14 ScalarE's ended at 583.65, 3.9 us after SyncE had issued a 512 KB weight load (579.71), and key issues followed it at once. In the 33 tiles 14 of the eleven kernels that leave it in its place it ends 3.9 to 4.2 us after that issue, whether it takes 1.43 us or 2.10; moved to the end of the unit (e7) it takes 0.73. That it waits for this transfer is likely but was not tried apart from it.
- A VectorE instruction can be longer beside one of GpSimd's: in the changed kernel the 128x512 subtraction takes 0.68 us alone, 1.22 beside a 128x256 rotation step (L657) and 1.78 beside a weight split (L661).
- TensorE's granted clock fell to 0.65 of full speed (1.00 is the 2.4 GHz level, the lower one is 1.2) between 71 and 80 us, when it had no instruction for 9 us in tile 0. It was 1.00 from 60 to 71, 0.68 from 80 to 86, 0.80 from 86 to 94 and 1.00 from 132 to 140. The eight value products at 80.21 took 2.07 us; the same kind of eight took 1.05 at 67.87, before the stall. So a stall of the start costs more than its own length.
